# Graph layers by one-hot products: TensorE's small sums written to PSUM in order of address, and one bias column taken four steps later

### Which function is being tuned?

```python
def L0(x, edge_row, edge_col, edge_vals, weight):
    msgs = x[edge_col] * edge_vals[:, None]
    return segment_sum(msgs, edge_row, n) @ weight

def L1(x, edge_attr, u, W1, b1, g1, be1, W2, b2, g2, be2, W3, b3, edge_index):
    agg = segment_sum(edge_attr, edge_index[1], n)
    h = concatenate([x, agg, broadcast(u)], axis=1)
    h = layer_norm(relu(h @ W1 + b1), g1, be1)
    h = layer_norm(relu(h @ W2 + b2), g2, be2)
    return h @ W3 + b3

x = layernorm(x + L0(x, src, dst, edge_weight, weight))
x = layernorm(x + L1(x, edge_attr_128, u, W1, b1, ..., stack([src, dst])))
```

### Which lines change?

TensorE's sums by threes used to read `in_set` in order of address and to write PSUM with a stride of six words; they now write PSUM in order and read `in_set` with a stride of 78 elements. The two count products used to write with a stride of 26 words; they now write in order and read `count` with a stride of six elements. The two products that subtract one-hots (L1207, L1208) stay. ScalarE copies the bias column in step 20 and no longer in step 16; TensorE makes it in step 16 as before. `FIRST`, the number of unrolled steps, goes from 17 to 21, so that the loop of four runs once; the guards with `PART_ENDS[1:-1]` and `[:-1]` leave out only the entry for 25.

```diff
@@
-FIRST = 17
+FIRST = 21
@@ ScalarE, step g
-                if isinstance(g, int) and g + AHEAD + 2 in PART_ENDS[1:]:
+                if isinstance(g, int) and g + AHEAD + 2 in PART_ENDS[1:-1]:
                     rows_to_f32(PART_ENDS.index(g + AHEAD + 2) + 1)
-                if isinstance(g, int) and g == PART_ENDS[-2]:
+                if isinstance(g, int) and g == FIRST - 1:
                     act.wait_ge(s["bias_mm"], 1)
                     nc.scalar.activation(bias[0][:, 0:1], bias_ps, ACT.Copy).then_inc(s["bias"], 1)
-                if isinstance(g, int) and g + 1 in PART_ENDS:
+                if isinstance(g, int) and g + 1 in PART_ENDS[:-1]:
@@ TensorE, sum_threes
-                to = sums_ps[:, 0:B * JT].rearrange("p (b i) -> p i b", i=JT)
-                by_three = in_set[p][:].rearrange("p (i k) b -> p i k b", k=THREE)
+                by_three = in_set[p][:].rearrange("p (i k) b -> p k b i", k=THREE)
                 for k in range(THREE):
-                    i = MM(to, ident16[:], by_three[:, :, k, :], start=(k == 0), stop=(k == THREE - 1))
+                    i = MM(sums_ps[:, 0:B * JT], ident16[:], by_three[:, k, :, :], start=(k == 0), stop=(k == THREE - 1))
                 i.then_inc(s["sums_in"], 1)
@@ TensorE, count_ranks
-                whole = base_ps[p][:, 0:B * J].rearrange("p (j b) -> p b j", b=B)
+                whole = base_ps[p][:, 0:B * J]
+                by_bucket = count[p][:].rearrange("p b i -> p i b")
                 by_three = base_ps[p][:, 0:B * J].rearrange("p (i k b) -> p i k b", k=THREE, b=B)
                 of = in_set[p][:].rearrange("p (i k) b -> p i k b", k=THREE)
-                MM(whole, before[:], count[p][:, :, JT - 1:JT].to_broadcast([P, B, J]), start=True, stop=False)
-                MM(whole.rearrange("p b (i k) -> p b i k", k=THREE), ident16[:],
-                   count[p][:].unsqueeze(3).to_broadcast([P, B, JT, THREE]), start=False, stop=False)
+                MM(whole, before[:], by_bucket[:, JT - 1:JT, :].to_broadcast([P, J, B]), start=True, stop=False)
+                MM(whole, ident16[:], by_bucket.unsqueeze(2).to_broadcast([P, JT, THREE, B]), start=False, stop=False)
                 MM(by_three[:, :, 0:2, :], minus16[:], of[:, :, 2:3, :].to_broadcast([P, JT, 2, B]), start=False, stop=False)
                 MM(by_three[:, :, 0, :], minus16[:], of[:, :, 1, :], start=False, stop=True).then_inc(s["base"], 1)
```

More of the change, by code:

```diff
@@ L870, in window_step @@
                    edge_fields.unsqueeze(2).to_broadcast(by_field), ALU.mult).then_inc(s["values"], 1)
-                if isinstance(g, int) and g + AHEAD in PART_ENDS[1:]:
+                if isinstance(g, int) and g + AHEAD in PART_ENDS[1:-1]:
                     prepare(PART_ENDS.index(g + AHEAD) + 1)
@@ L1231, in window_step @@
                 i.then_inc(s["rec_mm"], 1)
-                if isinstance(g, int) and g + AHEAD + 1 in PART_ENDS[1:]:
+                if isinstance(g, int) and g + AHEAD + 1 in PART_ENDS[1:-1]:
                     turn_rows_in(PART_ENDS.index(g + AHEAD + 1) + 1)
```

### Where does the old version spend its time?

How to read it: one execution, slowest core, us unless ns; L and a number is a source line. 1 busy time by engine, 2 the same in 40 slices (tenths; PEclk the granted TensorE clock), 3 DMA queues, 4 the chain that set the end, 5 groups by cost and what they waited for, 6 DMA issues and landing times.

```text
span 446.0 us, 14881 instructions
## 1 busy us (share of the span) xinstructions
PE 410.7 (92%) x5508; PEld 368.3 (83%) x5508; DVE 378.3 (85%) x731; ACT 309.2 (69%) x934; POOL 24.0 (5%) x70
## 2 busy tenths in 40 slices
PE   3769897897979999899999999999999999999995
PEld 2538676786758779899999999999999999999973
DVE  2798999899969999999889888988889888889345
ACT  1476968998499973566766676677777676766652
POOL 5454000000010000000000000000000000000000
PEclk9988989998989999999999999999999999999998
DMA  5374489988948500000000000000000000000000
GB/s 131 97 261 122 119 242 268 323 203 244 366 131 249 177 0 4 2 1 1 9 7 7 7 7 7 7 6 9 6 7 11 10 7 7 9 6 7 8 8 23
DMA packets 31573, 34.74 MB, mean 78 GB/s; under 512 B 4852, under 2 KB 31516, under 8 KB 31516
## 3 DMA queue, kind: packets, MB, share of 16 engines
q1 hardware_dynamic: 28284, 33.63, 24.8%
q10 hardware_dynamic: 2400, 0.06, 0.3%
q0 software_dynamic: 832, 0.24, 0.3%
HBM read 32.33 MB, written 1.60 MB: 76 GB/s over the span
## 4 chain that ended last, share of the span: by engine, by line
PE 67%; SPq 10%; DVE 8%; issue 5%; DMA 4%; ACT 4%; ACTq 0%; DVEq 0%
PE bank L1317 33%; PE bank L1307 16%; PE bank L1243 4%; SPq L316 4%; SPq L318 3%; DMA arena<-in_edge_attr 3%; ACT arena L517 3%; PE bank L1361 2%; PE bank L1326 2%; DVE arena L877 1%; SPq L416 1%; PE bank L1229 1%; PE bank L1338 1%; DVE arena L868 1%; PE bank L1356 1%
## 5 line engine op out<-in xcount | busy, mean ns | idle before, releaser
L1317 PE MATMUL bank<-arena,x_sb 125*128 125x125 f32 x1250 | 160.9, 279 | 0.8 <-ACT arena L585 0.8
L1317 PEld LDWEIGHTS bank<-arena,x_sb 125*128 125x128 f32 x1250 | 147.3, 192 | 3.7 <-ACT arena L585 0.9
L585 ACT ACTIVATE arena<-bank 125x500 f32<-125x500 f32 (+1 forms) x175 | 93.9, 546 | 67.7 <-PE bank L1307 36.8
L922 DVE TENSOR_TENSOR arena<-arena,records 128x3328 f16<-128x3328 f16 (+1 forms) x54 | 94.7, 1758 | 0.1
L1307 PE MATMUL bank<-arena 128*128 128x125 f16 x1300 | 83.8, 218 | 1.4 <-DVE arena L922 0.7
L1307 PEld LDWEIGHTS bank<-arena 128*128 128x128 f16 x1300 | 78.1, 98 | 2.5 <-issue 1.8
L517 ACT ACTIVATE arena<-number,lo_now 128x96 f32<-128x96 f32 (+2 forms) x300 | 76.4, 341 | 0.8
L1243 PE MATMUL bank<-arena 128*32 128x128 f32 x1800 | 61.0, 293 | 6.0 <-ACT agg L557 3.1
L1243 PEld LDWEIGHTS bank<-arena 128*32 128x32 f32 x1800 | 53.0, 118 | 9.5 <-issue 7.2
L917 DVE TENSOR_TENSOR arena<-records,node_no 128x3328 f16<-128x3328 f16 (+1 forms) x27 | 47.6, 1762 | 4.3 <-issue 3.4
L913 DVE TENSOR_TENSOR arena<-records,node_no 128x3328 f16<-128x3328 f16 (+1 forms) x27 | 47.4, 1755 | 0.4 <-ACT records L548 0.4
(11 more groups left out here) (166 smaller groups left out, 480.7 us busy)
## 6 DMA issues: line engine op xcount, KB each, us to landing
arena<-in_edge_attr SPq DMA_DIRECT2D x25, 1152.0 KB, 8.3
x_sb<-in_x SPq DMA_DIRECT2D x5, 312.5 KB
out<-result SPq DMA_DIRECT2D x25, 62.5 KB
src_rows<-in_src SPq DMA_DIRECT2D x24, 9.0 KB
w_rows<-in_edge_weight POOLq DMA_DIRECT2D x20, 9.0 KB, 3.5
dst_rows<-in_dst SPq DMA_DIRECT2D x18, 9.0 KB
dst_all<-in_dst SPq DMA_DIRECT2D x1, 207.5 KB
w_sb<-in_L_gnn_W SPq DMA_DIRECT2D x2, 64.0 KB
```

The source lines that it names most:

```text
L585: nc.scalar.activation(adj[k][:, 0:n], adj_ps[k][0:W, 0:n], ACT.Copy).then_inc(s["adj"], 1)
L922: TT(by_pairs(weighted[p][k], at), by_pairs(src1h, at), from_records(b, 2 + k, at), ALU.mult) \
L1317: i = MM(agg0_ps[p][:, 0:W], x_sb[:, slot, :], adj[ORDER[p][q]][:, c * W:(c + 1) * W], start=(slot == 0), stop=(slot == TILES - 1))
```

### How fast was the old version?

| what | value |
|---|---|
| time, median of 3 | 447.56 us (446.35 to 449.38) |
| the profiled execution's own time | 447.65 us |
| span of its trace | 446.0 us |
| mean granted TensorE clock | 0.978 of 2.4 GHz |
| busy: TensorE, VectorE, ScalarE | 410.7 us (92%), 378.3 us (85%), 309.2 us (69%) |
| edge stage | until about 162 us |
| busy from 90 to 120 us: TensorE, VectorE, ScalarE | 26.68, 29.35, 24.55 us of 30; DMA 90% |
| busy from 120 to 150 us: TensorE, VectorE, ScalarE | 26.89, 25.03, 26.06 us of 30; DMA 69% |
| count products of 468 columns (L1204, L1205), on the chain | 0.39 us each |

### Faster or slower?

Run time went up by 2.0%.

The kernel got slower: 457.14 us (median of 4 runs, 455.39 to 457.79), beside 448.06 us before (median of 4, with one run more than in the table ahead of the prediction); ratio 1.0199, 95% interval 1.0153 to 1.0245. The forecast was 442.2 us, with a range from 440.0 to 445.3 us.

What follows compares the result with a forecast made beforehand. The prediction took the edge stage's three engines as almost in balance, with ScalarE at 4.87 us setting the pace of the last eight windows. It summed 447.6 - 4.9 - 0.5 = 442.2 us, range 440.0 to 445.3 us.

Steps and rivals of the forecast that it cites:

- second term: Edge stage, TensorE's sums and count products: order without strided writes saves up to 0.6 us a window, taken as 0.5 us.
- strongest rival: Edge stage, TensorE: strided reads at four times plain column time, 1.2 us more a window, about 461 us; slower by over 1%: 0.06.
- first term: Edge stage, window 16: copying the bias column at step 20 removes ScalarE's 5.1 us wait for TensorE's product, worth 4.9 us.

### Why was the prediction wrong?

The kernel before took 448.06 us and the changed one 457.14 us; forecast were 442.2 us and a gain of 5.4 us.

**The main cause.** The new order made TensorE read its moving operand (the fp16 input `in_set` or `count`, of which each column makes one column of the result) with a stride, and that costs more than the stride in the PSUM writes that it removed. Measured with products of 468 columns added between the two stages, a column costs 0.42 ns in order, 0.84 ns with a stride of 2, 6 or 26 words in the write, 1.32 ns with a stride of 12 bytes in the read (the count products' new stride), and 1.82 ns with 156 bytes (that of the sums by threes). In the changed kernel the three sums took 0.87 us where they had taken 0.40, the count products 0.63 and 0.62 us instead of 0.39 each: 0.94 us more in a window for which the three engines had needed 4.57 (TensorE), 4.65 (VectorE) and 4.87 us (ScalarE) before. So TensorE became the slowest of the three and set the edge stage at 5.51 us a window. With TensorE's two functions put back and the rest of the change kept, the kernel took 441.07 us; with only those two functions changed it took 460.77 us, beside 447.32 us for the kernel before on the same chip.

**The step that failed** is the second term of the sum: the new orders could save up to 0.6 us of TensorE a window if reads with a stride run at full rate, which no row showed, and this was taken as a gain of 0.5 us in all, with TensorE the fastest of the three engines after the change. Measured were 0.94 us more of TensorE a window, and TensorE the slowest of the three. Half of it was right: strided writes did cost twice the time per column, and writes in order save 0.2 us for 468 columns. The other half, the price of the strided reads, was not shown by any row, and was set to zero. The strongest rival of the prediction named just this mechanism and priced it at four times the plain column time, 1.2 us a window, 461 us in all. Measured were 1.32 / 0.42 = 3.1 times and 1.82 / 0.42 = 4.3 times, 0.94 us a window and 457.14 us. Mechanism and size were both near, and a loss of over 1% had been given 6 chances in 100. The rows could not tell the two cases apart, so the chance should have been far larger and the range should have reached to it.

**The clue was in the rows after all.** In the kernel before, the plainest difference between products at 0.44 ns a column (0.82 us for 1872) and products at 0.85 ns (0.40 us for 468) was the write stride; that this engine pays for layout was therefore the prediction's own reading, and the added products confirm it (0.42 and 0.84 ns). A change that moves the stride from one side to the other then needs a price for the other side. The Trainium skill, SBUF — State Buffer, Door 1: The DMA port swizzle, has such a price in kind: accesses that cross to a new 16-byte line pay. By that rule the new reads (12 and 156 bytes apart) would be slower, and the traces agree, with 1.32 and 1.82 ns a column. For PSUM, the Trainium skill, Advanced Engine Details and Errata, Memory Cachelines, says that any non-contiguous pattern significantly slows matmuls. The traces agree: a stride of 2 words cost as much as one of 26, 0.84 ns a column against 0.42.

**The first term was near in size.** ScalarE's wait of 5.1 us for the bias product at window 16 was forecast to be worth 4.9 us. With the copy four steps later, four more unrolled steps and TensorE's orders as before, the kernel took 441.07 us: 6.2 us less than the kernel before (447.32 us on that chip) and 5.5 us less than the kernel with only the four more unrolled steps (446.53 us). The way there was in part another than forecast. The wait had a second price that the prediction left out: TensorE in its turn waited 3.1 us for ScalarE's copy of the sums, and behind it the kernel before ran its feature products in 3.57 us instead of 2.17, at a granted clock of 0.59 (timeline of TensorE, then the window, where the clock is the third number from the right):

```profile
128.88 3.57 PE L1243 MATMUL bank<-arena 128*32 128x128 f32 x72 [3.11 <-ACT agg L557]
...
135.07 2.17 PE L1243 MATMUL bank<-arena 128*32 128x128 f32 x72
```

```profile
128.80:132.40 3.60, 3.52 (x73) 3.17 (x74) 1.24 (x3) 3.54 (x14) 0.00 (x0) 0.59 0.02 5
```

The wait and the slower products are 4.5 us together, beside the 4.2 us by which the node stage began earlier in the profiled execution without them. The slower products do not come every time: in the profiled execution of the kernel with only the unrolling, TensorE waited 2.9 us for the copy of the sums, its feature products then took 2.17 us, and the node stage began 161.9 - 159.7 = 2.2 us later than without the wait. The 5.5 us are a difference of medians and no single pair of traces shows them.

**A smaller miss.** The prediction took ScalarE's 4.87 us as the pace of the last eight windows. That did not hold even with TensorE's orders as before and only the bias column moved: the chain of that kernel has TensorE there, at 4.57 to 4.66 us a window. ScalarE had been the pacemaker only because of the 5 us that it was late; otherwise it starts them ahead and TensorE has not had to wait for it when the stage ends. A period read from an engine that is late is its own speed, and not the stage's once it is no longer late.

**How the parts add.** The bias move with the unrolling is worth 6.2 us with TensorE's orders as before (447.32 to 441.07), but only 460.77 - 457.14 = 3.6 us with the new orders. With these and the copy where it was, ScalarE stood 7.65 us for the bias product, but TensorE then waited only 2.17 us for ScalarE and ran its next feature products 1.5 us slower, 3.7 us in all; that ScalarE's slack in the longer windows took up the rest is likely, not shown. The new orders cost 460.77 - 447.32 = 13.5 us with the stall in the kernel and 457.14 - 441.07 = 16.1 us without it. (The 457.14 us are from another series than the rest, in which the kernel before took 0.7 us more, so sums with it are good to about 1 us.)

At the first comparison of the node stage, the new orders without the stall show as 172.65 - 159.66 = 13.0 us of the profiled executions. The start times of the record products put 44.6 - 37.2 = 7.4 us of that into the last eight windows (0.93 us each), and the rest into the earlier ones. It is less than 0.93 us for each of the 25 windows because TensorE does not set all of them: in one where VectorE prepares the next rows and is on the chain in both kernels, the record products start 8.52 us after the last ones with the new orders and 8.98 us with the old. The 13.0 us are 14 windows of 0.93 us, where the strongest rival had reckoned with some 20.

### What carries over to other kernels?

A stride doesn't go away when it is moved from the output to the moving operand of a matmul; compare both sides by the bytes between neighbouring reads and writes, and prefer the side whose price is known. Where engines are balanced within a few per cent (here 4.57, 4.65 and 4.87 us a window), a change of an engine that is not the limit needs its worst price too, not only its best, for a few tenths of a microsecond make it the limit. A wait of one engine for another's tiny product costs by where the product stands in the other's order of work; if nobody needs the result yet, take it some steps later, when it has long been there. Here that was worth 5.5 us.

### What did the runs show of the hardware that was not expected?

- TensorE's fp32 writes to PSUM with a stride of 2, 6 or 26 words cost twice the plain time per column, the same at all three: 3.14 us for 3744 columns in each group, 1.58 us in order.
- TensorE's reads of fp16 with a stride of 4 bytes are almost free (1.65 us against 1.58), with 8 bytes they cost double (3.36 us), with 156 bytes 4.3 times (6.82 us).
- The price of a read with a stride of 78 elements did not follow TensorE's clock. In the groups of reads with a stride of 26 and 78 elements the granted clock fell to 0.50, 1.2 GHz, though TensorE was busy throughout, directly after a group of reads with a stride of 6 at 0.97. With a stride of 78 a column took 1.82 ns there, and 0.87 us / 468 = 1.86 ns in the changed kernel at a granted clock of 1.00. The windows of the kernel with the added products, with strides of 6, 26 and 78 elements (the granted clock is the third number from the right):

```profile
182.40:187.40 5.00, 5.00 (x10) 0.94 (x8) 0.00 (x0) 0.00 (x0) 0.00 (x0) 0.97 0.00 0
187.40:193.80 6.40, 6.40 (x9) 1.01 (x8) 0.00 (x0) 0.00 (x0) 0.00 (x0) 0.50 0.00 0
193.90:200.60 6.70, 6.70 (x9) 0.98 (x8) 0.00 (x0) 0.00 (x0) 0.00 (x0) 0.50 0.00 0
```
